# Attention turns in four groups, with joint roots for the head norms

## What was changed

The turns of a step stand in four groups in TensorE's order: P0 with the logits of tile t-3 (before: of tile t-2, later in the step) and x2; P1 and x; k, q1 and q2; q3 and q4. The two weighted halves stand next to each other. The turn of k goes to the PSUM bank `work[:, 4]`. GpSimd takes the roots of k, q1 and q2 in one operation and those of q3 and q4 in another, and scales all five. ScalarE and VectorE have their instructions in a matching order; the squares of q4 stand behind the first two copies of the attention output.

```diff
-        ACT_NORM = 3
@@ gpsimd
-            def rms_norm(t, j):
+            def head_roots(t, n, first, last):
+                s = slice(4 * first, 4 * last + 4)
+                pool.wait_ge(squared, t * 5 + (last + 1))
+                pool.tensor_tensor(meansq[:, s], sumsq[:, s], eps[:, 1:1 + 4 * (last + 1 - first)], ALU.add
+                                   ).then_inc(ms_ready, 1)
+                pool.wait_ge(ms_ready, t * 2 + (n + 1))
+                pool.tensor_tensor(rnorm[:, s], meansq[:, s], neg_half[:, s], ALU.pow).then_inc(rn_ready, 1)
+                pool.wait_ge(rn_ready, t * 2 + (n + 1))
+            def rms_norm(j):
...
-                    rms_norm(t, 0)
-                    for j in range(1, 5):
-                        rms_norm(t, j)
+                    head_roots(t, 0, 0, 2)
+                    for j in range(3):
+                        rms_norm(j)
+                    head_roots(t, 1, 3, 4)
+                    for j in range(3, 5):
+                        rms_norm(j)
@@ scalar (step)
                     squares(t, 1)
+                    squares(t, 2)
+                if has(t, -1):
+                    probs_high(t, 0)
...
+                if has(t, -3):
+                    take_logits(t, 3)
                 if has(t, -2):
...
                     act.activation(x2_h[:, p, :, :], turned, ACT.Copy).then_inc(x2_high, 1)
...
                     squares(t, 3)
                 if has(t, -1):
                     probs_high(t, 1)
-                if has(t, 0):
-                    squares(t, 4)
+                if has(t, 1):
+                    x_highs(t + 1)
...
                 for u in range(2):
-                    if u == 1 and has(t, 1):
-                        x_highs(t + 1)
+                    if u == 1 and has(t, 0):
+                        squares(t, 4)
...
                     for j in range(4):
-                        if j == 1:
-                            act.wait_ge(rn_ready, t * 5 + (ACT_NORM + 1))
...
-                            ins_.then_inc(normed_act, 1)
+                        if j == 2:
+                            act.wait_ge(proj_taken, t * 6 + 6)
...
+                            act.activation(v_own[:, p, 0, :], v32[:, :], ACT.Copy).then_inc(v_high, 1)
@@ tensor (step)
-                for j in range(6):
-                    if j == 5 and has(t, -1):
-                        turn_probs(t - 1, 0)
-                    if has(t, 0):
+                if has(t, 0):
+                    for j in range(5):
                         project(t, j)
-                    if j == 2 and has(t, -2):
...
+                if has(t, -1):
+                    turn_probs(t - 1, 0)
...
+                if has(t, -3):
+                    gate_logits(t, 3)
+                if has(t, -2):
+                    for kc in range(KC):
+                        ins_ = pe.transpose(yb[:, C + kc * P:C + kc * P + P], xn2[:, p, kc * P:kc * P + P], ident[:, :])
+                    ins_.then_inc(x2_turned, 1)
+                if has(t, 0):
+                    project(t, 5)
...
                     turn_probs(t - 1, 1)
+                if has(t, 1):
+                    if has(t, -1):
+                        pe.wait_ge(p_split, t * 2 - 1)
...
+                    turn_tile(np_, t + 1)
...
                         weighted_values(pp, u)
...
+                if has(t, 0):
+                    for j in range(3):
+                        turn_qk(t, j)
                 if has(t, -1):
...
+                    output_heads(t - 1, 0)
+                    output_heads(t - 1, 1)
+                if has(t, 0):
+                    turn_qk(t, 3)
+                    turn_qk(t, 4)
                     if has(t, -1):
-                        output_heads(t - 1, g)
+                        pe.wait_ge(o_split, t * 4 - 1)
+                    scores(t, 0)
+                if has(t, -1):
+                    output_heads(t - 1, 2)
+                    output_heads(t - 1, 3)
                 if has(t, 0):
                     pe.wait_ge(qk_split, t * 5 + 5)
                     scores(t, 1)
```

More of the change, by code:

```diff
@@ L97, in attention_pass @@
         neg_half = sb("neg_half", [P, NH + NKV])
-        eps = sb("eps", [P, 5])
+        eps = sb("eps", [P, 1 + 3 * NKV])
         xt = sb("xt", [P, 2, C])
@@ L157, in attention_pass @@
         ms_ready, rn_ready = sem("ms_ready"), sem("rn_ready")
-        normed, normed_act = sem("normed"), sem("normed_act")
+        normed = sem("normed")
         v_high, v_split = sem("v_high"), sem("v_split")
@@ L306, in _ @@
             pool.memset(eps[:, 0:1], LN_EPS).then_inc(pool_consts, 1)
-            pool.memset(eps[:, 1:5], RMS_EPS * HD / QK_GAIN ** 2).then_inc(pool_consts, 1)
+            pool.memset(eps[:, 1:], RMS_EPS * HD / QK_GAIN ** 2).then_inc(pool_consts, 1)
             pool.wait_ge(ident_zero, 1)
@@ L395, in squares @@
                 act.wait_ge(proj_taken, t * 6 + (j + 1))
-                wait_for(act, ms_ready, t * 5 + (j + 1) - 5)
+                wait_for(act, ms_ready, t * 2 + (-1 if j < 3 else 0))
                 for h in range(4):
@@ L414, in exponents, with take_logits @@
                 act.activation(probs[:, heads, :], probs[:, heads, :], ACT.Exp).then_inc(expd, 1)
+            def take_logits(t, behind):
+                wait_for(act, lg_done, t - (behind - 1))
+                act.activation(logits[:, bass.ds(t - behind, 1), :], yb[:, 0:NE + 1].unsqueeze(1), ACT.Copy
+                               ).then_inc(lg_taken, 1)
             turn_x = turn[:, 1, :].rearrange("p (s k n) -> p s k n", s=2, k=KC)
@@ L430, in step @@
                     squares(t, 1)
+                    squares(t, 2)
+                if has(t, -1):
+                    probs_high(t, 0)
+                if has(t, -2):
+                    act.wait_ge(x2_turned, t - 1)
+                if has(t, -3):
+                    take_logits(t, 3)
                 if has(t, -2):
                     pk, _ = at(k, p, -2)
-                    act.wait_ge(x2_turned, t - 1)
-                    wait_for(act, lg_done, t - 2)
                     turned = yb[:, C:2 * C].rearrange("p (k n) -> p k n", k=KC)
@@ L439, in step @@
                 if has(t, 0):
-                    squares(t, 2)
-                if has(t, -1):
-                    probs_high(t, 0)
-                if has(t, 0):
                     squares(t, 3)
@@ L446, in step @@
                     probs_high(t, 1)
-                if has(t, 0):
-                    squares(t, 4)
+                if isinstance(t, int) and t == T + 1:
+                    take_logits(t, 2)
+                if has(t, 1):
+                    x_highs(t + 1)
                 if isinstance(t, int) and t == 0:
@@ L472, in step @@
                     wait_for(act, s_done, t * 2)
-                    act.activation(kt_h[:, :, :], turn[:, 0, :].rearrange("p (h n) -> p h n", h=NKV),
+                    act.activation(kt_h[:, :, :], work[:, 4, :].rearrange("p (h n) -> p h n", h=NKV),
                                    ACT.Copy, scale=w_small[:, 7:8]).then_inc(qk_high, 1)
[L475 to L478, removed]
                     for j in range(4):
-                        if j == 1:
-                            act.wait_ge(rn_ready, t * 5 + (ACT_NORM + 1))
[L482 to L486, removed]
-                            ins_.then_inc(normed_act, 1)
+                        if j == 2:
+                            act.wait_ge(proj_taken, t * 6 + 6)
+                            for b in range(2):
+                                wait_for(act, pv_done[b], t * 2 - 2)
+                            act.activation(v_own[:, p, 0, :], v32[:, :], ACT.Copy).then_inc(v_high, 1)
                         act.wait_ge(qk_turned, t * 5 + (j + 2))
                         act.activation(qt_h[:, :, 4 * j:4 * j + 4, :],
-                                       turn[:, 1 - j % 2, :].rearrange("p (h b n) -> p b h n", h=4, b=2),
+                                       turn[:, j % 2, :].rearrange("p (h b n) -> p b h n", h=4, b=2),
                                        ACT.Copy).then_inc(qk_high, 1)
@@ L528, in q_low, with probs_low @@
                 dve.tensor_tensor(qt_l[:, :, 4 * j:4 * j + 4, :],
-                                  turn[:, 1 - j % 2, :].rearrange("p (h b n) -> p b h n", h=4, b=2),
+                                  turn[:, j % 2, :].rearrange("p (h b n) -> p b h n", h=4, b=2),
                                   qt_h[:, :, 4 * j:4 * j + 4, :], ALU.subtract).then_inc(qk_split, 1)
+            def probs_low(t, u):
+                dve.wait_ge(p_high, t * 2 + (u - 1))
+                dve.tensor_tensor(pt_l[:, u, :, :], turn[:, 1 - u, :].rearrange("p (i n) -> p i n", i=GQ),
+                                  pt_h[:, u, :, :], ALU.subtract).then_inc(p_split, 1)
             def add_bias(t, j):
@@ L620, in step @@
                     add_bias(t, 3)
[L621 to L637, removed]
+                if has(t, 1):
+                    x_normalise(nk, np_, t + 1)
```

(95 more changed lines are left out.)

## The computation

```python
# x (64, 64, 256), ctx (64, 64, 256); 16 query heads, 4 key/value heads, 128 wide
h = layernorm(x)
q = rmsnorm((h @ Wq + bq).heads(16), qn_w)
k = rmsnorm((ctx @ Wk + bk).heads(4), kn_w)
v = (ctx @ Wv + bv).heads(4)
probs = softmax(q @ k.T / sqrt(128) + mask)
x = x + tanh(g_xattn) * ((probs @ v) @ Wo)
router = layernorm(x) @ gate_w.T              # "logits" in the kernel; the experts come behind
```

## Where the time went without the edit

| | us |
|---|---|
| median of 3 runs | 1168.32 (1168.24 to 1169.83) |
| profiled execution, its own time | 1167.33 |
| its span in the profile | 1165.6 |
| TensorE busy | 1090.0 (94%) |
| VectorE busy | 827.3 (71%) |
| GpSimd busy | 683.3 (59%) |
| ScalarE busy | 680.8 (58%) |

### One profiled run, no edit

One profiled execution on the slowest core, in us unless ns is written; L12 is line 12 of the kernel. 1 busy time (PEld: TensorE's weight loads), 2 busy tenths in 40 slices (PEclk: granted clock), 3 DMA queues, 4 the chain that ended last, 5 costly groups with the idle time before them and its releaser, 6 DMA issues. The chain is left out here.

```text
span 1165.6 us, 27434 instructions
## 1 busy us (share of the span) xinstructions
PE 1090.0 (94%) x8498; PEld 963.3 (83%) x8499; DVE 827.3 (71%) x1718; ACT 680.8 (58%) x2324; POOL 683.3 (59%) x881
## 2 busy tenths in 40 slices
PE   5899999999999999999999999848999799999997
PEld 3688888888888888888888888737877799998886
DVE  5878878887887887888788787647444556663666
ACT  5667775776776677677667767422244355553222
POOL 4677776777777677777767777532765000003773
PEclk9899999999999999999999999769999899999999
DMA  8111211121121112112111211154676444444664
GB/s 290 36 43 47 62 61 46 42 78 42 46 68 53 46 46 74 43 45 72 48 46 51 69 38 34 37 166 156 214 250 214 132 136 131 133 128 141 203 208 127
DMA packets 103152, 113.72 MB, mean 98 GB/s; under 512 B 10169, under 2 KB 90434, under 8 KB 102722
## 3 DMA queue, kind: packets, MB, share of 16 engines
q1 hardware_dynamic: 89666, 87.89, 24.1%
q0 software_dynamic: 6144, 16.79, 4.3%
q10 hardware_dynamic: 7296, 8.46, 2.4%
HBM read 62.76 MB, written 50.33 MB: 97 GB/s over the span
## 5 line engine op out<-in xcount | busy, mean ns | idle before, releaser
L399 ACT ACTIVATE sq_junk<-qk 128x128 bf16<-128x128 f32 x640 | 188.5, 298 | 58.3 <-DVE qk L541 58.0
L1204 POOL DMA_INDIRECT ex_all<-sorted_y,slot x64 | 66.3, 1036 | 185.7 <-DMA sorted_y<-raw_p 166.5
L343 POOL TENSOR_TENSOR rnorm<-meansq,neg_half 128x4 f32<-128x4 f32 x160 | 161.5, 1010 | 12.5
L62 PE MATMUL yb<-wo_h,ot_h 128*128 128x256 f32 x512 | 155.6, 304 | 12.6 <-DVE ot_l L648 12.6
L528 DVE TENSOR_TENSOR qt_l<-turn,qt_h 128x512 f16<-128x512 f32 x128 | 85.6, 689 | 89.1 <-ACT qt_h L489 89.1
L64 PE MATMUL yb<-wo_h,ot_l 128*128 128x256 f32 x512 | 145.2, 284 | 0.0
L63 PE MATMUL yb<-wo_l,ot_h 128*128 128x256 f32 x512 | 144.7, 283 | 0.0
L348 POOL TENSOR_TENSOR qk<-qk,rnorm 128x512 f32<-128x512 f32 x128 | 133.2, 1040 | 10.0
L325 POOL TENSOR_TENSOR probs<-probs,row_max 128x512 f32<-128x512 f32 x64 | 68.9, 1076 | 98.9 <-DVE row_max L565 98.9
L399 ACT ACTIVATION_READ_ACCUMULATOR sq_junk<-qk 128x1 f32 x640 | 121.5, 190 | 0.0
L541 DVE TENSOR_TENSOR qk<-work,bias 128x512 f32<-128x512 f32 x160 | 105.9, 679 | 18.5 <-PE work L64 18.5
(11 more groups left out here) (217 smaller groups left out, 3465.3 us busy)
## 6 DMA issues: line engine op xcount, KB each, us to landing
sorted_x<-zeros SPq DMA_DIRECT2D x32, 288.0 KB, 2.7
raw_p<-sorted_x SPq DMA_DIRECT2D x36, 256.0 KB, 2.8
sorted_y<-raw_p SPq DMA_DIRECT2D x36, 256.0 KB, 2.2
xt<-in_x_dram SPq DMA_DIRECT2D x32, 128.0 KB, 2.2
ct<-in_ctx_dram SPq DMA_DIRECT2D x32, 128.0 KB, 2.2
xr<-in_x_dram SPq DMA_DIRECT2D x32, 128.0 KB, 2.0
x_scratch<-x SPq DMA_DIRECT2D x32, 128.0 KB, 1.7
x_scratch<-xn SPq DMA_DIRECT2D x32, 128.0 KB, 1.8
```

What stands on the lines that cost most here:

```text
L62: eng.matmul(out, stat_hi, mov_hi, start=first, stop=False)
L343: pool.tensor_tensor(rnorm[:, s], meansq[:, s], neg_half[:, s], ALU.pow).then_inc(rn_ready, 1)
L399: ins_ = act.activation(sq_junk[:, col:col + HD], qk[:, col:col + HD], ACT.Square, scale=1.0 / QK_GAIN, accum_out=sumsq[:, 4 * j + h:4 * j ...
```

## A guess before measuring

TensorE was taken to set the attention pass's pace, about 22.65 us a step over 32 steps. Savings of 0.65 us a step were spent as waits on a new 22.6 us chain (some 22.7 with signals): 1169 us, 1155 to 1184.

## Timing with the edit

About level: a run takes 0.31% more time than it did.

The changed kernel takes 1174.47 us (median of 15 runs, 1170.96 to 1176.35) against 1170.46 us for the kernel before, measured again beside it (15 runs, 1167.35 to 1172.52). The ratio is 1.0031, 95% interval 1.0020 to 1.0041: slower by some 3.6 us, or 0.3%.

The account below looks back on a forecast made before the run.

Parts of the forecast that it names:

- the chain that ends with q4: Across ScalarE, GpSimd and TensorE: first weighted half, output copies, q4's squares, roots, scalings, q4's turn; claimed 22.6 us a step.
- Joining turns saves little by itself: On TensorE: four turns in a row take about 0.44 us, eight about 0.87 us, so no visible entry price.
- The two spared changes to and from the 64-row products: On TensorE: two of four changes a step go, each near 0.1 us dearer, about 0.2 us saved.
- The wait of 0.44 us for the low part of the attention output: On TensorE, once a step: claimed to go, because three turns now stand before it.
- the rest: End of the summed step, after q4's turn and scores: output heads 2.9 us and further scores 0.8 us.
- the first term: Start of the summed step: the first weighted half was to begin about 10.6 us into it.
- the place of the waits: On TensorE: the saving was to be spent as waits ahead of q2's and q4's turns, the step unchanged.
- The estimates of 2.25 us and 1.6 us for powers of 12 and 8 columns: On GpSimd: joint root times, estimated from 0.56 us for 1 column and 1.01 us for 4.
- the way to faster: Cheaper eight-column power, VectorE's low part of q2 as limit: about 22.3 us a step, near 1157 us; faster 0.38.

## Looking back

### Why the prediction was right, and where it was short

The forecast was no change with a lean to slower, 1169 us (1155 to 1184); measured were 1174.47 us, 0.31% over the kernel before.

The main cause of the loss is the chain that ends with q4. The change puts the squares of q4 on ScalarE behind two output copies, the roots of q3 and q4 behind those squares, and both scalings behind the roots on GpSimd; q4's turn on TensorE then waits for GpSimd once a step. So the wait that the change removed, 0.39 us a step for the low part of the attention output, is replaced by two of 0.57 us together, and the step went from 22.60 to 22.79 us. With the power of q3 and q4 replaced by a multiplication (1.65 us down to 0.20 us) the kernel took 1161.4 us, 0.93% less than the changed kernel, and the wait was gone. With the squares of q4 alone moved ahead of the output copies it took 1166.6 us, 0.4% less, and no longer differed from the kernel before (ratio 0.9991, 0.9976 to 1.0005). The scaling of q3, 1.0 us, also came back from ScalarE to GpSimd and stands on this chain; no run put it back, so its share is open.

- "Joining turns saves little by itself" was read from starts: four turns held TensorE 0.44 us and eight 0.87 us in the kernel before, so eight in a row are no cheaper than two groups of four. In the changed kernel eight in a row (q1 and q2) held it 0.91 us. No run tested the grouping alone.
- The two spared changes to and from the 64-row products were forecast at 0.1 us each. Pairs of such products start 0.12 us apart, and the step into or out of them took 0.21 us in the trace, about 0.09 us more. The Trainium skill, in "TensorEngine Tiling (Array Packing)", section "Key Properties", says that a change of the tiling mode drains TensorE; the later start agrees with that, though the trace doesn't show the drain itself. The start behind that one was late too: 0.22 us to the second pair going in, 0.16 us (where turns start 0.11 us apart) to the second turn coming out. Counted with these, two changes come to some 0.35 us by my estimate, and the forecast of 0.2 us was low; but the same late second start follows a mere wait as well. What the spared changes were worth in the whole isn't separated from the waits.
- The wait of 0.44 us for the low part of the attention output did go, barely: in one step of the changed kernel that part was finished 0.06 us before the first output head began.
- The chain was summed at 22.6 us, with signals some 22.7 us, from the durations of the kernel before. The step after was 22.79 us on average, in one step link by link: 10.50 us to the first weighted half (10.6 forecast), 0.98 and 0.98 (0.98 and 0.96), 1.34 for the squares with the signal to GpSimd (1.17), 2.01 for the roots (2.0), 2.04 for the scalings (2.0), 1.25 for q4's turn and the scores (1.14), 3.71 for the rest (3.7). The mechanism was right. The terms that were short are the squares (0.17 us: 0.09 us because 1.17 us was read from start to start, and the last operation ends later than the next one starts; the rest is the signal to GpSimd) and q4's turn with the scores (0.11 us); the first term was 0.10 us too long.
- The step that failed is the place of the waits: the saving was to be spent as waits ahead of q2's and q4's turns. GpSimd had q2 ready at 418.75 us, before TensorE came to it at about 419.08 us, and there was no wait. The second wait was one that the prediction had not named, ahead of the second weighted half: with x turned ahead of both halves and the logits moved away, nothing but one half was left to cover the split of P1. It left the sum as it was, which was luck: the first output head could not start before the low part of the attention output was there, with that wait or without it. It was not what cost the time: with k's turn put between the halves, the wait went and the kernel took 1172.6 us, 1.0036 of the kernel before against 1.0031.
- The estimates of 2.25 us and 1.6 us for powers of 12 and 8 columns came out at 2.28 and 1.65 us. The 12-column root was not on the path: without it the ratio was 1.0035, and GpSimd only waited 2.74 us instead of 0.64 us for the squares of q4.
- The end of the attention pass was not in the forecast. By the two traces the start of the last tile's projections had fallen 5.2 us behind, but the pass ended only 2.9 us later. So the nearness of the total is in part luck.
- "Eight columns cost less, and the vector engine's low part of q2 is the limit, about 22.3 us a step" was the way to faster. With the power of q3 and q4 replaced by a multiplication the step became 22.41 us, and by the start times that low part, done 0.47 us after q3's turn had begun, was then the last thing that q4's turn needed.

### What to carry to other kernels

When a busy engine is to lose its waits, follow what each moved instruction feeds, through every engine in program order, and add it up to the next step's start: here 0.4 us of waits a step were removed and 0.57 us of others put in their place (10.4 and 15.1 us in about 26.4 steps). A wait in the list is not yet a cost: one of two new ones was filled without any change in the time, since the next product on TensorE needed a result that came no earlier for it. And a joint operation saves its fixed part, but it starts when the last of its inputs is there; so the last input's producer has to move forward with it.

### What the runs showed of the hardware

GpSimd's power of a 128-partition operand took 0.56 us for 1 column, 1.01 us for 4, 1.65 us for 8 and 2.28 us for 12: by a straight line through these, about 0.4 us and 0.16 us a column. A multiplication of the same 8 or 12 columns took 0.20 and 0.21 us, so nearly all of a root's time is the power itself, and between 8 and 12 columns it grows by 0.63 us where the multiplication grows by 0.01 us.
